# Gate and up product of an FP4 feed-forward in three rounded passes, and the chain of its input one step ahead, beside an attention

**Profiler page.** One profiled execution on the slowest core, in us unless ns is written; L12 is line 12 of the kernel. 1 busy time (PEld: TensorE's weight loads), 2 busy tenths in 40 slices (PEclk: granted clock), 3 DMA queues, 4 the chain that ended last, 5 costly groups with the idle time before them and its releaser, 6 DMA issues. The chain is left out here.

```text
span 2356.5 us, 42501 instructions
## 1 busy us (share of the span) xinstructions
PE 2167.2 (92%) x13914; PEld 1434.9 (61%) x13914; DVE 1794.7 (76%) x4355; ACT 1493.5 (63%) x2635; POOL 1591.0 (68%) x1756
## 2 busy tenths in 40 slices
PE   3999999999999999999999659999999999996994
PEld 2666666666666666666666336666666666664883
DVE  6777777777777777777776458888888888884995
ACT  4545454555455545555554638888888888896883
POOL 5666666666667666766676627887888788883563
PEclk9999999999999999999999869999999999998997
DMA  5000000000000000000000010000000000000554
GB/s 180 25 3 4 2 4 2 3 3 4 2 3 3 4 3 2 4 3 3 2 1 1 28 30 11 17 11 20 16 11 15 20 11 15 7 7 27 163 166 142
DMA packets 59060, 57.50 MB, mean 24 GB/s; under 512 B 9953, under 2 KB 44193, under 8 KB 58721
## 3 DMA queue, kind: packets, MB, share of 16 engines
q1 hardware_dynamic: 52800, 42.54, 6.0%
q0 software_dynamic: 4992, 10.30, 1.3%
q10 hardware_dynamic: 1056, 2.10, 0.3%
HBM read 36.31 MB, written 18.60 MB: 23 GB/s over the span
## 5 line engine op out<-in xcount | busy, mean ns | idle before, releaser
L728 ACT ACTIVATE probT<-score_t 128x512 f32<-128x512 f32 (+3 forms) x768 | 335.2, 489 | 560.3 <-PE score_t L578 556.1
L993 POOL TENSOR_TENSOR prob_sum<-prob_sum,probT 128x1024 f32<-128x1024 f32 (+3 forms) x256 | 415.9, 1625 | 50.0 <-ACT probT L728 26.7
L824 DVE TENSOR_REDUCE neg_part<-work 128x2 f32<-128x1024 f32 (+3 forms) x256 | 250.4, 1021 | 131.7 <-PE work L558 131.7
L590 PE MATMUL av<-probT,v_sb 128*64 128x512 f32 (+3 forms) x1536 | 288.4, 496 | 0.0
L1616 PE MATMUL l_bank<-l_h,l_w 128*128 128x512 f32 x512 | 230.4, 593 | 1.0 <-ACT l_x L1720 1.0
L1748 DVE TENSOR_SCALAR l_xhat<-l_bank,l_mv,l_rstd 128x128 f32<-128x128 f32 x512 | 173.1, 401 | 47.0 <-POOL l_rstd L1508 40.7
L1665 ACT ACTIVATE l_h<-l_bank,l_col 128x512 f32<-128x512 f32 x256 | 175.4, 687 | 23.4 <-PE l_bank L1583 22.3
L985 POOL TENSOR_SCALAR_AFFINE_SELECT probT<-probT 128x256 f32<-128x256 f32 x256 | 119.5, 467 | 96.3 <-ACT probT L728 96.2
L590 PEld LDWEIGHTS av<-probT,v_sb 128*64 128x64 f32 x1536 | 96.0, 136 | 141.0 <-issue 108.6
L1000 POOL TENSOR_TENSOR prob_sum<-probT 128x768 f32<-128x768 f32 x64 | 136.1, 2127 | 53.9 <-ACT probT L728 53.9
L824 DVE TENSOR_REDUCE neg_max<-work 128x2 f32<-128x256 f32 (+3 forms) x128 | 103.3, 826 | 84.7 <-PE work L558 84.7
(11 more groups left out here) (301 smaller groups left out, 6104.2 us busy)
## 6 DMA issues: line engine op xcount, KB each, us to landing
e_w_raw<-in_e_w SPq DMA_DIRECT2D x46, 256.0 KB
sorted_rows<-sink SPq DMA_DIRECT2D x1, 6072.0 KB, 19.2
e_rows<-sorted_rows SPq DMA_DIRECT2D x23, 264.0 KB, 3.3
l_w<-in_l_w SPq DMA_DIRECT2D x16, 256.0 KB, 2.9
resid<-in_x SPq DMA_DIRECT2D x4, 512.0 KB, 7.7
ffn_x_raw<-in_x SPq DMA_DIRECT2D x32, 64.0 KB, 1.8
out<-resid SPq DMA_DIRECT2D x8, 256.0 KB, 2.3
w_raw<-in_wqkv SPq DMA_DIRECT2D x1, 1536.0 KB, 8.4
```

Of the source, the lines that this page charges most:

```text
L590: ins = pe.matmul(av[half(h), c0:CH], v_sb[:, t // 2 % 2, j, t % 2 * P + h * DH:t % 2 * P + h * DH + DH], probT[:, n % RING, h, c0:CH], st ...
L728: act.activation(probT[:, n % RING, h, c0:CH], st[:, (2 * n + h) % 3, c0:CH], ACT.Exp, scale=SCALE)\
L824: slots.release(dve.tensor_reduce(to.rearrange("p h a -> p (h a)"), work[:, slots.at("rows", n, r), :, 0:width], AX.X, ALU.max, negate=Tru ...
L993: pool.tensor_tensor(to, to, slot, ALU.add).then_inc(summed.sem, 1)
```

**Starting point.**

| | us |
|---|---|
| median of 3 runs | 2361.34 |
| profiled execution | 2358.35 |
| its span | 2356.5 |
| TensorE matmul busy | 2167.2 (92%) |
| VectorE busy | 1794.7 (76%) |
| ScalarE busy | 1493.5 (63%) |
| GpSimd busy | 1591.0 (68%) |
| TensorE busy from 90 to 1150 us | 1042.80 of 1060, granted clock 1.00 |
| VectorE, ScalarE, GpSimd busy there | 779.90, 542.63, 708.20 |

**Reference program.**

```python
def fp4_quant_dequant(x):             # blocks of 16
    scale = jnp.maximum(jnp.max(jnp.abs(xb), axis=-1, keepdims=True) / 6.0, 1e-12)
    idx = jnp.searchsorted(_MID, jnp.abs(xb / scale))
    return (_GRID[idx] * jnp.sign(xn) * scale).reshape(shape)
...
gate = fp4_linear(x, w_gate)          # 352 x 128
y = fp4_linear(x, w_up)               # 352 x 128
h = jax.nn.silu(gate) * y
return fp4_linear(h, w_down)          # 128 x 352
...
xn = _layernorm(x, axis=-1)
x = x + attention(xn) + ffn(xn)       # causal, with a ghost term in the denominator
```

**Modification.** Gate and up weights and the turned x are kept as high and low parts, and their product is three rounded single passes per half instead of one full float32 product. VectorE writes the low part of x from the same PSUM slot and now releases it. The turning of x moves from step 2 to step 1; its block scales from the end of the turn before to step 3 of the turn before, its binades from step 1 to step 5 of the turn before, and GpSimd's division and rounding of it accordingly. The attention values are copied straight into `av_sb` and multiplied there in place.

```diff
@@ -254,18 +254,22 @@
                 act.wait_ge(turned.sem, c + 1)
                 act.activation(k.x_hi[:, chunk(c)], bank[c % 4][:], ACT.Copy).then_inc(hi_kept.sem, 1)
 
+            def keep_gate_up():
+                for j in range(2):
+                    act.wait_ge(wturned.sem, 3 * j + 3)
+                    act.activation(raw.wgu_hi[:, j * INNER:(j + 1) * INNER], bank[GATE + j][:, 0:INNER], ACT.Copy)\
+                       .then_inc(wkept.sem, 1)
+
             act.preload_act_table_set("natural_log_exp_and_others")
             for c in range(CHUNKS):
                 normalise(c)
                 if c:
                     keep_hi(c - 1)
+                if c == 1:
+                    keep_gate_up()
             keep_hi(CHUNKS - 1)
             act.wait_ge(raw.attn_loaded, ATTN_LOADS)
             act.activation(raw.w_hi[:], w_raw[:], ACT.Copy).then_inc(w_split.sem, 1)
-            for j in range(2):
-                act.wait_ge(wturned.sem, 3 * j + 3)
-                act.activation(raw.wguT[:, j * INNER:(j + 1) * INNER], bank[GATE + j][:, 0:INNER], ACT.Copy)\
-                   .then_inc(wkept.sem, 1)
             act.wait_ge(wturned.sem, 9)
             for j, (at, w) in enumerate(IC):
                 act.activation(raw.wdT[0:w, j, :], bank[DOWN][0:w, j * P:(j + 1) * P], ACT.Copy)\
@@ -303,6 +307,10 @@
                 statistics(b)
             low_half(0)
             low_half(1)
+            for j in range(2):
+                dve.wait_ge(wkept.sem, j + 1)
+                dve.tensor_tensor(raw.wgu_lo[:, j * INNER:(j + 1) * INNER], bank[GATE + j][:, 0:INNER],
+                                  raw.wgu_hi[:, j * INNER:(j + 1) * INNER].bitcast(F32), ALU.subtract)
             quantize_weights(wd_rows[:], wdq_rows[:], INNER // QB)
             for c in range(2, CHUNKS):
                 low_half(c)
@@ -396,8 +404,9 @@
     steps = [
         [("rows", t, 10)] * lives(t) + [("rows", t, 11)] * lives(t)
         + [("qk", n, 0), ("qk", n, 1)] * lives(n),
-        [("rows", n, 0), ("rows", n, 1)] * lives(n) + [("neg", t, 1)] * lives(t) + [("den", t - 1, 1)] * lives(t - 1),
-        [("rows", n, 2), ("rows", n, 3)] * lives(n) + [("ffn_x", n)] * lives(n)
+        [("rows", n, 0), ("rows", n, 1)] * lives(n) + [("neg", t, 1)] * lives(t) + [("den", t - 1, 1)] * lives(t - 1)
+        + [("ffn_x", n)] * lives(n),
+        [("rows", n, 2), ("rows", n, 3)] * lives(n)
         + [("out", t - 1, 1)] * second(t - 1),
         [("rows", n, 4), ("rows", n, 5)] * lives(n) + [("den", t, 0)] * lives(t)
         + [("ffn_up", n)] * lives(n) + [("v", n, 0)] * (lives(n) and n % 2 == 0),
@@ -426,7 +435,6 @@
         neg_part = sbuf(ctx, nc, "neg_part", [P, 2, 2, TC])
         neg_row = sbuf(ctx, nc, "neg_row", [P, 2, CH], F32R)
         rden = sbuf(ctx, nc, "rden", [P, CH])
-        av_raw = sbuf(ctx, nc, "av_raw", [P, 2, CH])
         av_sb = sbuf(ctx, nc, "av_sb", [P, 2, 2, CH])
         st = psum(ctx, nc, "score_t", [P, 3, CH])
         work = psum(ctx, nc, "work", [P, 2, 2, CH])
@@ -436,7 +444,8 @@
         fx = sbuf(ctx, nc, "ffn_x", [P, D])
         fx_t = [sbuf(ctx, nc, f"ffn_x_tmp{i}", [P, D]) for i in range(2)]
         fx_max, fx_scale, fx_rinv = (sbuf(ctx, nc, f"ffn_x_{n}", [P, D // QB]) for n in ("max", "scale", "inverse"))
-        fxT = sbuf(ctx, nc, "ffn_x_turned", [P, D])
+        fx_hi = sbuf(ctx, nc, "ffn_x_high", [P, D], F32R)
+        fx_lo = sbuf(ctx, nc, "ffn_x_low", [P, D], F32R)
         sig = sbuf(ctx, nc, "ffn_sigmoid", [P, INNER])
         gu = sbuf(ctx, nc, "ffn_gate_up", [P, 2, INNER])
         fh_t = [sbuf(ctx, nc, f"ffn_h_tmp{i}", [P, INNER]) for i in range(2)]
@@ -466,7 +475,7 @@
         added = count("attn_added", 2)
         x_in = [count(f"ffn_x_in{i}", 16) for i in range(2)]
         x_normed, x_scaled, x_binade = count("ffn_x_normed", 1), count("ffn_x_scaled", 4), count("ffn_x_binade", 2)
-        x_pool, x_turned = count("ffn_x_rounded", 4), count("ffn_x_turned", 1)
+        x_pool, x_turned, x_high = count("ffn_x_rounded", 4), count("ffn_x_turned", 1), count("ffn_x_high", 1)
         gated, clamped, sig_made = count("ffn_gate_up_ready", 1), count("ffn_gate_clamped", 1), count("ffn_sigmoid", 3)
         h_made, h_scaled, h_div = count("ffn_h_made", 2), count("ffn_h_scaled", 4), count("ffn_h_divided", 1)
         h_links, hq_done, h_turned = count("ffn_h_links", 4), count("ffn_hq_done", 1), count("ffn_h_turned", 1)
@@ -637,8 +646,10 @@
                 slots.wait_free(pe, "ffn_up", m)
                 slots.wait_done(pe, "ffn_x", m)
                 for i in range(2):
-                    ins = pe.matmul(work[:, slots.at("ffn_up", m), i, 0:INNER], fxT[:],
-                                    raw.wguT[:, i * INNER:(i + 1) * INNER], start=True, stop=True)
+                    to, w = work[:, slots.at("ffn_up", m), i, 0:INNER], slice(i * INNER, (i + 1) * INNER)
+                    pe.matmul(to, fx_hi[:], raw.wgu_hi[:, w], start=True, stop=False)
+                    pe.matmul(to, fx_hi[:], raw.wgu_lo[:, w], start=False, stop=False)
+                    ins = pe.matmul(to, fx_lo[:], raw.wgu_hi[:, w], start=False, stop=True)
                 ins.then_inc(gated.sem, 1)
 
             def ffn_turn_h(m):
@@ -684,12 +695,12 @@
                         turn_neg(t, 1)
                     if step == 1 and lives(t - 1):
                         denominators(t - 1, 1)
+                    if step == 1 and then:
+                        ffn_turn_x(n)
                     if step == 3 and now:
                         denominators(t, 0)
                     if step == 4 and then:
                         turn_neg(n, 0)
-                    if step == 2 and then:
-                        ffn_turn_x(n)
                     if step == 3 and then:
                         ffn_up(n)
                     if step == 4 and now:
@@ -730,9 +741,8 @@
 
             def copy_av(t, g):
                 act.wait_ge(valued.sem, valued.at(t, TC if g == 0 else UNITS))
-                if t:
-                    act.wait_ge(av_done.sem, av_done.at(t - 1, g + 1))
-                act.activation(av_raw[:, g, :], av[:], ACT.Copy).then_inc(av_out.sem, 1)
+                hold(act, outed, outed.at(t // 2 - 1, g + 1))
+                act.activation(av_sb[:, t % 2, g, :], av[:], ACT.Copy).then_inc(av_out.sem, 1)
 
             def invert(t, g):
                 p = t // 8 * 2 + t % 2
@@ -754,7 +764,7 @@
             def ffn_keep_x(m):
                 act.wait_ge(x_turned.sem, m + 1)
                 hold(act, gated, m)
-                slots.release(act.activation(fxT[:], work[:, slots.at("ffn_x", m), 0, 0:P], ACT.Copy), "ffn_x", m)
+                act.activation(fx_hi[:], work[:, slots.at("ffn_x", m), 0, 0:P], ACT.Copy).then_inc(x_high.sem, 1)
 
             def ffn_keep_up(m):
                 act.wait_ge(gated.sem, m + 1)
@@ -795,14 +805,14 @@
                     exps(t, 3)
                 if lives(t - 1):
                     invert(t - 1, 1)
+                if then:
+                    ffn_keep_x(n)
                 if lives(t + 2):
                     ffn_normalise(t + 2)
                 for step in range(2, 6):
                     if now:
                         exps(t, 2 * step)
                         exps(t, 2 * step + 1)
-                    if step == 2 and then:
-                        ffn_keep_x(n)
                     if step == 2 and now:
                         copy_av(t, 0)
                     if step == 3 and now:
@@ -868,8 +878,8 @@
             def normalised(t, g):
                 dve.wait_ge(inverted.sem, inverted.at(t, g + 1))
                 dve.wait_ge(av_out.sem, av_out.at(t, g + 1))
-                dve.tensor_tensor(av_sb[:, t % 2, g, :], av_raw[:, g, :], rden[:], ALU.mult)\
-                   .then_inc(av_done.sem, 1)
+                own = av_sb[:, t % 2, g, :]
+                dve.tensor_tensor(own, own, rden[:], ALU.mult).then_inc(av_done.sem, 1)
 
             def add_out(t, g):
                 b = t % 8 // 2
@@ -899,6 +909,11 @@
                 hold(dve, x_turned, m)
                 binades(Chain(dve, x_binade, m), fx_t[0][:], fx_t[1][:]).then_inc(x_binade.sem, 1)
 
+            def ffn_low_x(m):
+                dve.wait_ge(x_high.sem, m + 1)
+                slots.release(dve.tensor_tensor(fx_lo[:], work[:, slots.at("ffn_x", m), 0, 0:P],
+                                                fx_hi[:].bitcast(F32), ALU.subtract), "ffn_x", m)
+
             def ffn_clamp(m):
                 slots.wait_done(dve, "ffn_up", m)
                 hold(dve, h_made, h_made.at(m, 0))
@@ -929,6 +944,7 @@
                                                 work[:, slots.at("ffn_down", m), 0, 0:P], ALU.add), "ffn_down", m)
 
             ffn_scale_x(0)
+            ffn_binades_x(0)
             for t in range(-1, TURNS + 1):
                 n, now, then = t + 1, lives(t), lives(t + 1)
                 if now:
@@ -940,11 +956,11 @@
                     keep_low(n, 1)
```

(18 more changed lines are left out.)

**Forecast.** TensorE was taken to set the pace of the attention stage, busy 1042.8 of 1060 us. A gain of 9 us less 1.5 charged gave 7.5, so about 2354 us, with 8 chances in 10 for 2345 to 2361.

**Effect.**

| | before | after |
|---|---|---|
| median, us | 2361.49 (4 runs) | 2380.94 (4 runs, 2380.34 to 2382.40) |
| profiled execution, us | 2358.35 | 2382.40 |
| its span, us | 2356.5 | 2380.5 |
| TensorE busy from 90 to 1150 us | 1042.80 | 1029.60 |
| VectorE busy there | 779.90 | 798.61 |

A forecast was written before the change was run, and what follows sets the result against it.

The forecast's parts named there:

- The gate and up product in six rounded passes: TensorE, once a turn: six passes of 352 columns, 0.96 us plus steps between modes, take 1.15 us instead of 1.38.
- 7 to 13 us over 32 turns: Attention stage: the shorter product saves TensorE 0.23 us a turn, or 0.4 if the steps between modes cost nothing.
- just ahead of the maxima whose lateness already makes TensorE wait: VectorE, third step: block scales of x, 0.92 us, move there; charged 1 to 2 us together with operations at turn's end.
- The turning of x moves one step ahead but stays the same work: Attention turns: turning x one step earlier is the same work, with no cost entered in the sum.
- GpSimd may stretch the binades at the turn's end: Turn's end: two more VectorE operations run beside GpSimd's additions and may lengthen; charged 1 to 2 us with the scales.
- The rival of the prediction: Scales delay the maxima, TensorE waits 0.92 us every turn: 29 us less 9 gained, near 2381 us; slower given 0.10.

**Why the prediction was wrong.**

Forecast was 2354 us (2345 to 2361), faster; measured were 2380.94 us against 2361.49. "The turns" below is the time from the first to the last turning of the maxima in the profile.

The main cause: four small VectorE operations, the block scales of x, were put right ahead of the addition of the bias to v in step 3. That addition frees one of the two PSUM slots through which TensorE works, and had 0.6 us of slack. The scales took 1.33 us there, so in every second turn the row scores behind it started 1.2 us late (a wait of 1.04 us in the profile). Of the 1.33 us, 0.5 came from one operation of 128x8 elements that took 0.67 us beside a multiplication on GpSimd, and takes 0.17 while GpSimd is idle. With the scales alone moved out of there, to a gap of VectorE in step 1, the wait vanished, the turns took 13.4 us less (1229.8 for 1243.2), and the kernel took 2363.98 us. With the scales alone moved ahead in the kernel before, it took 2367.43 us instead of 2360.35, with a wait of 0.6 us at the same place, and the turns took 7.2 us more. So the move is shown to be enough for a loss, and to be most of this one.

Point by point:

- The gate and up product in six rounded passes: forecast 1.15 us instead of 1.38, measured 1.16. Right, though 1.15 gives 7 us over 32 turns, and the sum took 9. But the step from there to "7 to 13 us over 32 turns" assumed that TensorE's saved time ends up in the total. In the turns that project v it went into a longer wait for VectorE, which starts its part before that product and isn't earlier for it: the wait was 0.6 us with the scales alone moved ahead, and 1.04 us in the changed kernel, of which the saved 0.22 is one half and VectorE's longer binades of h (2.23 us for 2.00) the other. Even in the kernel with the passes alone, everything else about x left at its old place, only 3.5 of the 7 us stayed in the turns (1223.4 for 1226.9): the low half of x, which VectorE takes in step 2 there, delays the release of the output's slot, and the row scores there take 0.2 us longer in every second turn.
- The scales move "just ahead of the maxima whose lateness already makes TensorE wait", charged with 1 to 2 us together with the binades: this is the step that failed. It looked at the maxima, and not at what stands between: the addition of v, in half of the turns. The wait for the maxima at the turning of h did not grow, it halved (7.3 us in 27 waits before, 3.8 in 14 after), since in every second turn the new wait took its place. The term was 13.4 us.
- "The turning of x moves one step ahead but stays the same work", put at nothing: wrong by 6.5 us, shown by moving it back in the kernel with the scales in the gap (1223.3 us of turns for 1229.8, 2358.56 us in all). In step 1 it costs 0.41 us for the 0.26 that it freed in step 2, and in every other turn those 0.26 us turned into a wait of 0.3 us for the normalised values. Together that would be over 9 us; with the turning back in step 2 the low half of x delays the output's slot again, which takes some 3 us of it away.
- GpSimd may stretch the binades at the turn's end (the two operations that take the power of two of each value of x): it did, to 1.13 us for 0.22, in 13 of 32 turns, and no harm is seen, since VectorE idles 1.79 us behind them.
- The rival of the prediction, that the scales delay the maxima, TensorE waits the full 0.92 us in every turn and the kernel ends near 2381 us, had the right operations and, by chance, the right total. The wait was another one (for the slot of v), half as frequent and longer, and the remainder came from the turning.

The sum of the turns: 13.4 for the scales, 6.5 for the turning, less 3.6 that the passes with the rest of the change keep (1226.9 less 1223.3), 16.3 us.

The other 3 us of the 19.45 do not come from the turns, and what they come from is not shown. The two profiled executions differ by 24.0 us of span: 16.3 in the turns, 2.2 ahead of them (they begin at 64.8 for 62.6) and 5.5 behind them. What lies behind is almost all code that the change leaves alone, and it took 1064.4 to 1074.1 us in the profiles of the six kernels measured, so its 5.5 us say nothing of the change. Ahead of the turns the granted clock was 0.84 between 44 and 66 us, a mix of the two levels of 2.4 and 1.2 GHz, where the kernel before had 1.00. The start follows that clock: the three kernels with 1.00 there begin their turns at 62.6 to 63.1 us, the two with 0.84 at 64.8 and 65.3, and the kernel before with the scales alone moved, whose first stage is the old one, at 64.5 with 0.92. So the dip needs no change in the first stage; whether the change makes it more frequent is open.

**What to carry to other kernels.**

Before a small operation is moved on an engine that is not the bottleneck, look at the very next operation in program order that frees something the bottleneck takes, in each kind of turn there is, and compare the gap between its end and the bottleneck's next start with the length of what is moved. VectorE, 76% busy in the mean before, had 0.6 us of slack at one point of every second turn and idled for 2.2 us two steps earlier (1.9 in the changed kernel). A saving on the busiest engine is only worth what the next wait lets through: here half of it in the turns, even in the best arrangement, and the whole time of that kernel did not differ from before clear of noise (ratio 0.9991, 0.9979 to 1.0002).

**What the runs showed of the hardware.**

An operation on 128x8 elements took 0.67 us in place of 0.17 where GpSimd multiplied 128x352 elements at the same time (L894 at 530.58 beside GpSimd's 0.79 us from 530.43). It did so in the 30 turns with that multiplication beside it (0.66 or 0.67 us); in the other 2, and in all 32 with the scales in the gap, where GpSimd had nothing under way, it took 0.17. One on 128x352 took 2.23 us beside GpSimd's additions, and 0.34 at its shortest. GpSimd after:

```profile
524.15 4.88 POOL L1011 TENSOR_TENSOR prob_sum<-prob_sum,probT 128x1024 f32<-128x1024 f32 x2
530.43 0.79 POOL L1052 TENSOR_TENSOR ffn_h_tmp<-ffn_h_tmp,ffn_h_scale 128x352 f32<-128x352 f32 x1 [1.40 <-DVE ffn_h_tmp L937]
```

L894 ends at 531.25, just after GpSimd's operation at 531.22, and L899 ends at 526.73, 0.2 us after the first of GpSimd's pair of additions (2.37 us each): these two operations of VectorE end when the GpSimd operation that was under way has ended, or just behind it. The Trainium skill, page "SBUF — State Buffer", section "SBUF: two separate sides", has a rule for it: the port pair that GpSimd shares with VectorE, where VectorE works in a mode with two ports or reads two inputs from SBUF, is an exclusive lock, held for the whole instruction by whichever starts first. By that rule the price of a small operation depends on its neighbour on GpSimd more than on its size; the trace agrees, with 0.67 us for eight elements per partition.

The order of matmuls matters by tenths of a microsecond: a transpose between the denominators and the values cost 0.41 us with its neighbours, and 0.24 between scores and values (1.40 us from the last score pass to the first pass of the next scores before, 510.94 to 512.34, and 1.16 after without it, 519.95 to 521.11).
